# Rows of 12 chunks sent one by one by SyncE in the spread stage, and six groups in the maximum's ring

## The edit

In the spread stage the groups 4, 9 and 14 (12 chunks, 1536 rows) are no longer sent by GpSimd. Their rows go to a buffer of their own, `hand_rows`, and SyncE sends each row with a DMA whose address is a register; it loads the places 16 at a time from `nums`, to which TensorE and ScalarE turn them over at the start of the stage. In the maximum the ring has six groups in place of four. `fetch_row` is called nowhere.

```diff
--- before.py
+++ after.py
@@ -611,13 +611,27 @@
         skip_runtime_bounds_check_because="ends of buckets, or the spare columns behind them")[1]
 
 
+def send_row(nc, engine, queue, known, nums, p, row, table):
+
+    if p % 16 == 0:
+        known[:] = nc.values_load_multi_w_load_instructions(
+            nums[:, p:p + 16], engines=[engine], min_val=0, max_val=table.shape[0] - 1,
+            skip_runtime_bounds_check_because="sort_edges counts the places of all edges and holes")[1]
+    return queue.dma_start(table[bass.ds(known[p % 16], 1), :], row[p:p + 1, :])
+
+
 def spread_rows(nc, g, rec_dram, rows_dram):
 
     FIRST_COLS = SRING * BODY
+    by_hand = (4, 9, 14)
 
     with ExitStack() as ctx:
         m = Mem(nc, ctx, "spread")
         rows = m.sb("rows", [P, SRING * GRP, W_ROW])
+        hand_rows = m.sb("hand_rows", [P, len(by_hand), GRP, W_ROW])
+        nums = m.sb("nums", [GRP, len(by_hand), P], I32)
+        hand_out = [m.sem(f"hand_out_{n}") for n in by_hand]
+        turned, numbered = m.sem("turned"), m.sem("numbered")
         ring_place = m.sb("ring_place", [P, SRING * GRP], I32)
         ring_end = m.sb("ring_end", [P, SRING * GRP, RW])
         hot_b = m.sb("hot_b", [P, 4, GRP, P], BF16)
@@ -636,6 +650,9 @@
         def slot(r):
             return slice(r % SRING * GRP, (r % SRING + 1) * GRP)
 
+        def landings(n):
+            return 16 * GRP * sum(k % SRING == n % SRING and k not in by_hand for k in range(n))
+
         def in_full(turn_of):
             for i in range(SLOOPS):
                 turn_of(i, STURN)
@@ -648,16 +665,29 @@
         def _(sp):
             sp.dma_start(g.rec[0][:, 0:FIRST_COLS, :], rec_at[:, 0:FIRST_COLS, :]).then_inc(first_in, 16)
             sp.dma_start(g.rec[0][:, FIRST_COLS:CHP, :], rec_at[:, FIRST_COLS:CHP, :]).then_inc(rest_in, 16)
+            known = []
+            sp.wait_ge(numbered, 1)
+            for i, n in enumerate(by_hand):
+                sp.wait_ge(row_made, n + 4)
+                for q in range(GRP):
+                    for p in range(P):
+                        send_row(nc, mybir.EngineType.SP, sp, known, nums[q:q + 1, i, :], p, hand_rows[:, i, q, :],
+                                 rows_dram.ap()).then_inc(hand_out[i], 16)
+            for i in range(len(by_hand)):
+                sp.wait_ge(hand_out[i], 16 * GRP * P)
             for r in range(SRING):
-                sp.wait_ge(landed[r], 16 * GRP * ((total - r + SRING - 1) // SRING))
+                sp.wait_ge(landed[r], 16 * GRP * sum(k % SRING == r and k not in by_hand for k in range(total)))
 
         @block.scalar
         def _(act):
             def stage(i, r):
                 if beyond(i, r):
                     return
-                if not (isinstance(i, int) and i * STURN + r < SRING):
-                    act.wait_ge(landed[r % SRING], i * (16 * GRP * (STURN // SRING)) + 16 * GRP * (r // SRING))
+                n = i * STURN + r
+                if n >= SRING:
+                    act.wait_ge(landed[r % SRING], landings(n))
+                if n - SRING in by_hand:
+                    act.wait_ge(row_made, n - SRING + 4)
                 at = i * (STURN * GRP) + r * GRP
                 if at in (0, FIRST_COLS):
                     act.wait_ge(rest_in if at else first_in, 16)
@@ -679,6 +709,8 @@
             act.sem_inc(back, 2)
             for r in range(4):
                 stage(0, r)
+            act.wait_ge(turned, 1)
+            nc.scalar.copy(nums[:], p_r[0:GRP, 2, 0:len(by_hand), 0:P]).then_inc(numbered, 1)
             back_of(0, 0)
             in_full(turn_of)
 
@@ -695,8 +727,10 @@
 
             def make(i, r):
                 dve.wait_ge(gathered, i * STURN + (r + 5))
-                nc.vector.tensor_copy(rows[:, slot(r), D:D + 3], ring_end[:, slot(r), 4:7])
-                nc.vector.tensor_tensor(rows[:, slot(r), 0:D], p_r[:, r % 3, :, :],
+                n = i * STURN + r
+                made = hand_rows[:, by_hand.index(n), :, :] if n in by_hand else rows[:, slot(r), :]
+                nc.vector.tensor_copy(made[:, :, D:D + 3], ring_end[:, slot(r), 4:7])
+                nc.vector.tensor_tensor(made[:, :, 0:D], p_r[:, r % 3, :, :],
                                         ring_end[:, slot(r), 4].unsqueeze(2).broadcast_to([P, GRP, D]),
                                         ALU.mult).then_inc(row_made, 1)
 
@@ -710,6 +744,7 @@
 
             nc.vector.memset(g.acc2[:, 0, :], 0.0).then_inc(blank, 1)
             nc.vector.memset(rows[:, :, D + 3:W_ROW], 0.0)
+            nc.vector.memset(hand_rows[:, :, :, D + 3:W_ROW], 0.0)
             nc.vector.memset(g.acc[:, 0, :], 0.0)
             dve.sem_inc(row_made, 3)
             for r in range(3):
@@ -746,6 +781,11 @@
 
             tiles = []
             pe.sem_inc(gathered, 4)
+            pe.wait_ge(first_in, 16)
+            for k, n in enumerate(by_hand):
+                last = nc.tensor.transpose(p_r[0:GRP, 2, k, 0:P], g.rec[0][:, n * GRP:(n + 1) * GRP, 7], g.ident[:])
+            last.then_inc(turned, 1)
+            pe.wait_ge(numbered, 1)
             pe.wait_ge(blank, 1)
             turn_over(0, 0)
             in_full(turn_of)
@@ -754,12 +794,23 @@
         def _(pool):
             def turn_of(i, count):
                 for r in range(count):
+                    if i * STURN + r in by_hand:
+                        continue
                     pool.wait_ge(row_made, i * STURN + (r + 4))
                     for j in range(slot(r).start, slot(r).stop):
                         pool.indirect_dma_start(rows_dram.ap(), bass.IndirectOffsetOnAxis(
                             ap=ring_place[:, j:j + 1], axis=0), rows[:, j, :], None).then_inc(landed[r % SRING], 16)
 
             in_full(turn_of)
+
+
+def fetch_row(nc, engine, queue, known, nums, p, out, table):
...
 
 def both_sums(nc, g, h_dram, rows_dram):
@@ -1824,6 +1875,8 @@
 
 
     tail = LAST // 16 * 16
+    RING = 6
+    BODY = RING * GRP
     STRIPS = -(-CH // P)
     LEFT = CH - (STRIPS - 1) * P
     with ExitStack() as ctx:
```

More of the change, by code:

```diff
@@ L762, in _ @@
             in_full(turn_of)
+def fetch_row(nc, engine, queue, known, nums, p, out, table):
+    if p % 16 == 0:
+        known[:] = nc.values_load_multi_w_load_instructions(
+            nums[:, p:p + 16], engines=[engine], min_val=0, max_val=table.shape[0] - 1,
+            skip_runtime_bounds_check_because="sort_edges cuts the rows of all edges and holes off at the last one")[1]
+    return queue.dma_start(out[p:p + 1, :], table[bass.ds(known[p % 16], 1), :])
 def both_sums(nc, g, h_dram, rows_dram):
```

## The computation

```python
def _L0_gnn_ref(feat, src, dst, iw, ow, ...):
    h = (feat - mean) * jax.lax.rsqrt(var + EPS) * gamma + beta
    feat_in = h @ W_in + b_in
    feat_out = h @ W_out + b_out
    a_in = jax.ops.segment_sum(feat_in[src] * iw[:, None], dst, num_segments=N)
    a_out = jax.ops.segment_sum(feat_out[dst] * ow[:, None], src, num_segments=N)
...
def _L2_gnn_ref(x, edge_index, W, b_lin, att, b_conv):
...
    alpha = jax.nn.leaky_relu(s_i[dst] + s_j[src], 0.2)
    m = jax.ops.segment_max(alpha, dst, num_segments=n)
    a = jnp.exp(alpha - m[dst])
...
x = _layernorm(x + _L0_gnn_ref(...), axis=-1)
x = _layernorm(x + _L1_gnn_ref(...), axis=-1)
x = _layernorm(x + _L2_gnn_ref(...), axis=-1)
x = _layernorm(x + _L3_gnn_ref(...), axis=-1)
```

## Baseline

| | |
|---|---|
| time, median of 3 runs | 8585.55 us (8577.35 to 8589.08) |
| the profiled execution | 8590.87 us, span 8589.1 us |
| granted TensorE clock, mean | 0.746 of full speed |
| busy share of the span | PE 56%, PEld 35%, DVE 41%, ACT 20%, POOL 61% |
| software (indirect) DMA queue | 223616 packets, 552.46 MB |
| hardware DMA queue | 198274 packets, 480.43 MB |

### Profiler output for the unedited kernel

One profiled execution on the slowest core, in us unless ns is written; L12 is line 12 of the kernel. 1 busy time (PEld: TensorE's weight loads), 2 busy tenths in 40 slices (PEclk: granted clock), 3 DMA queues, 4 the chain that ended last, 5 costly groups with the idle time before them and its releaser, 6 DMA issues. The chain is left out here.

```text
span 8589.1 us, 69313 instructions
## 1 busy us (share of the span) xinstructions
PE 4830.2 (56%) x17029; PEld 2988.3 (35%) x17029; DVE 3561.4 (41%) x9205; ACT 1746.6 (20%) x7114; POOL 5245.7 (61%) x5610
## 2 busy tenths in 40 slices
PE   3202225555557777787455543777777876655544
PEld 1100014444445555544333332222223663333332
DVE  4201014333335555553222224444445776244445
ACT  0000001111123333311000003222223874100000
POOL 5677766666666666622666661666665882366665
PEclk6655557776778888897766666888788998766666
DMA  3001012222235655534333334666666884333333
GB/s 97 3 3 42 19 44 90 90 91 89 92 128 179 181 178 179 176 80 160 95 92 92 93 91 56 189 187 189 189 187 181 268 272 157 116 94 92 92 92 86
DMA packets 422270, 1037.18 MB, mean 121 GB/s; under 512 B 159965, under 2 KB 188161, under 8 KB 415235
## 3 DMA queue, kind: packets, MB, share of 16 engines
q0 software_dynamic: 223616, 552.46, 23.0%
q1 hardware_dynamic: 198274, 480.43, 17.5%
HBM read 716.22 MB, written 316.30 MB: 120 GB/s over the span
## 5 line engine op out<-in xcount | busy, mean ns | idle before, releaser
L942 POOL DMA_INDIRECT rel_rows<-relation_rows,rel_ring_row x1640 | 1557.2, 950 | 1199.7 <-ACT rel_ring_end L935 714.8
L954 PE MATMUL rel_sums<-rel_rows,rel_hot 128*128 128x256 f32 x3280 | 1192.5, 511 | 1170.4 <-issue 488.7
L954 PEld LDWEIGHTS rel_sums<-rel_rows,rel_hot 128*128 128x128 f32 x3280 | 790.0, 253 | 1573.8 <-issue 1025.6
L980 DVE TENSOR_TENSOR g_acc<-rel_sums,g_acc 128x256 f32 x1224 | 517.7, 423 | 1529.7 <-DMA records_by_dst<-g_big 642.8
L1927 POOL DMA_INDIRECT nmax_rows<-messages,nmax_ring_row x832 | 788.8, 948 | 568.8 <-ACT nmax_ring_row L1883 334.2
L759 POOL DMA_INDIRECT rows_by_src<-spread_rows,spread_ring_place x832 | 803.2, 965 | 456.4 <-issue 249.8
L836 POOL DMA_INDIRECT both_rows<-batch_normed,both_ring_row x832 | 791.4, 951 | 447.5 <-issue 228.2
L603 POOL DMA_INDIRECT records_by_dst<-sort_ring_rec,sort_ring_place x784 | 813.9, 1038 | 375.9 <-issue 248.0
L737 PE MATMUL spread_p_r<-g_big,spread_hot_t 128*128 x1664 | 624.2, 540 | 542.5 <-ACT spread_hot_t L672 272.8
L1975 DVE TENSOR_TENSOR g_big<-nmax_short,g_big 128x512 f32 x832 | 575.6, 692 | 644.7 <-PE nmax_short L1948 298.3
L1948 PE MATMUL nmax_short<-nmax_rows,g_ident_b 128*128 128x512 bf16 x2496 | 804.7, 438 | 0.0
(11 more groups left out here) (442 smaller groups left out, 6109.3 us busy)
## 6 DMA issues: line engine op xcount, KB each, us to landing
kept_rows<-nmax_rows SPq DMA_DIRECT2D x208, 536.0 KB
g_big<-kept_rows SPq DMA_DIRECT2D x208, 536.0 KB
both_out_rows<-rows_by_src SPq DMA_DIRECT2D x202, 520.0 KB
att_local_row<-local_of_edge SPq DMA_DIRECT2D x52, 512.0 KB
rel_rows<-relation_rows,rel_ring_row POOLq DMA_INDIRECT x1640
relation_rows<-mix_table SPq DMA_DIRECT2D x25, 1024.0 KB
relation_rows<-fin_table SPq DMA_DIRECT2D x25, 1024.0 KB, 3.9
rows_by_src<-spread_rows,spread_ring_place POOLq DMA_INDIRECT x832
```

The lines of the kernel that those rows point to most:

```text
L942: pool.indirect_dma_start(rows[:, j, 0:words], None, table, bass.IndirectOffsetOnAxis(ap=ring_row[:, j:j + 1], axis=0)).then_inc(landed[n ...
L954: last = nc.tensor.matmul(sums[:, unit % slots, 0:width], hot[:, j, :], rows[:, j, :], start=of == 0, stop=of == GRAIN[k] - 1)
L980: nc.vector.tensor_tensor(at, sums[:, unit % slots, 0:width], at, ALU.add).then_inc(added, 1)
```

## Timing with the edit

Change in run time: +3.0%.

The changed kernel takes 8837.4 us (median of 8 runs, 8823.1 to 8846.1) against 8585.5 us before: a ratio of 1.0295, 95% interval 1.0284 to 1.0307, or 252 us slower. The profiled execution has a span of 8839.3 us.

What follows compares the result with a forecast made beforehand. GpSimd, issuing one indirect DMA per chunk, was taken to mostly set the pace in both stages; 8585.5 - 13 (spread stage) - 95 (maximum) = about 8478 us, predicted as 8480 us, range 8395 to 8590.

Steps and rivals of the forecast that it cites:

- the price of a row: Spread stage: SyncE needs 0.74 us a row, 1140 us for 1536 rows, ending near 2405 us, just inside the stage.
- GpSimd's saving: Spread stage: three groups fewer for GpSimd, at most 3 x 5.9 = 18 us, taken as 13 us.
- The rival that I named: Spread stage: a row costs 0.95 us under load, the stage grows by 254 us, about 8745 us; slower had chance 0.19.
- SyncE's load price: Spread stage, part of a row's cost: 13 loads filled about 3.0 us, 0.23 us each.
- The ring's 95 us: Maximum: two more groups of slack save 95 us, half of GpSimd's 190 us wait for row numbers.

## Looking back

### Why the prediction was wrong

I forecast 8480 us; the kernel took 8837 us. The direction was wrong, and so were three steps: the price of a row, GpSimd's saving and the ring's.

**The main cause.** SyncE's train of 1536 rows took 1468 us, 1262.6 to 2730.1 us, and the stage's barrier waited for it: GpSimd was done at 2486 us, 15 us later than before, and stood at the barrier for 245 us, where it had stood 6 us before. The two, 15 and 239 us, are the whole loss of 252 us. With one group of the three given back to GpSimd the train ended at 2409 us, ahead of GpSimd, and the kernel took 8597.1 us, 15 us over the old time.

**The step that failed: the price of a row.** I took 0.74 us (0.51 us for the transfer, 0.23 us for the load of its place), from a stretch at 70 to 87 us in which SyncE sent with GpSimd silent, and had the train end at 2405 us, just inside the stage. Even for that state it was too much: alone SyncE needs 0.495 us (0.41 us for the row's three instructions, and 1.23 us for a load of 16 places), which would have ended the train near 1263 + 1536 x 0.495 = 2023 us. But beside GpSimd a row took 1.17 us on the mean, and this state was not in the stretch that I priced. Three runs say why:
- With a fill behind each of GpSimd's transfers, one every 2.2 us in place of 1.27 us, a row cost 0.50 us with all other engines at the same work, at two thirds of its pace. So it is how closely GpSimd's transfers follow each other.
- With GpSimd's rows cut to 64 bytes and the DMA engines busy 4% of the time, a row still cost 1.20 us. So it is not the bytes. Whether it is the issuing or the number of packets, two thirds of which were still made, stays open.
- With rows sent to fixed places, one instruction each in place of three, a row cost 0.50 us beside GpSimd at full pace. So it is each instruction that is held up, not each DMA; a MOVE between registers, 29 ns at the median, took up to 1407 ns.

**The rival that I named came out near the time (8745 us) for a wrong reason.** It had a row at 0.95 us under load, as 16 loads were to cost 6.97 us, and the train end near 2725 us; it ended at 2730 us. That is luck: 1.17 us beside GpSimd and 0.495 us behind it happen to come to 0.95 us over the whole train. In the kernel before, the loads of TensorE from 1245 to 2470 us, SyncE's loads at 70 to 87 us, and the timeline of TensorE and ScalarE in the gap of 6.97 us, which ends at 1792.07 us:

```profile
L1055 PEldq TENSOR_LOAD <-g_unit_tile x25: 1102/1297/1363, 1279.0 to 2414.9; - x25
...
L609 SPq TENSOR_LOAD <-sort_hole_at x2: 1187/2094/3002, 69.1 to 77.1; - x2
...
1784.71 0.39 PE L727 MATMUL spread_p_t<-g_ident_b,spread_hot_b 128*128 128x128 bf16 x4
...
1791.34 0.59 ACT L672 CAST spread_hot_t<-spread_p_t 128x512 f32<-128x512 bf16 x1 [4.29 <-DMA records_by_dst<-g_big]
```

That gap on TensorE was no load: its loads of 16 tile numbers took 1.30 us at the median in this stage, and none stands in that gap. TensorE waited there for ScalarE's copy, which started 6.2 us after the transposes that it copies and 4.3 us after ScalarE's own last instruction had ended. This fits that other engines are late while GpSimd sends, in the kernel before too. SyncE's load price came from the longer of two loads, 3.0 us; the other took 1.19 us. A gap that a view puts down to "issue" needs the instruction in it before it gets a price.

**GpSimd's saving, 13 us, had the wrong sign.** Freed of 12 chunks it ended 15 us later, as its waits for VectorE grew from 154 to 194 us in the same 1100 us (1300 to 2400 us; us, times, longest):

```profile
POOL rows_by_src L801 <- DVE spread_rows L733: 194.1, 45, 4.5
```

By the starts in the trace, 45 of VectorE's 181 groups in this stretch start more than 1 us after TensorE's products and VectorE's own last instruction are done (340 us in all), and each of GpSimd's 45 waits ends behind one of them. In the kernel before it is 59 of 184 (332 us), so this was there without SyncE's rows; with them GpSimd waits behind runs of 16 transfers, mostly 20 before, for about as long (4.3 and 4.7 us at the median). With rows to fixed places and all 832 chunks left to GpSimd it ended 20 us later: SyncE's train costs the stage more than three groups are worth. How it does so was not isolated.

**The ring's 95 us were 0.** From two more groups in the maximum's ring I expected 95 us; with the ring alone the ratio was 0.9999 (0.9990 to 1.0009). I had read GpSimd's wait of 141.9 us in 900 us as a lack of depth. But depth covers stalls only where the mean pace of those who empty the ring is faster than GpSimd's, and it was not: with six groups GpSimd waited 140.1 us in the same 900 us, and most of its runs were of 12 transfers, as with four. Nor was TensorE's work the limit; with two of four matmuls left out the transfers took 1190 us in place of 1209.5. The pause grew with the run of transfers ahead of it, 2.7 us behind 12 and 3.9 us behind 20 at the median. That the consumers are held up there as SyncE is in the spread stage, and as VectorE is late in it, fits this, but was not measured in the maximum; which instructions stand still there stays open.

The Trainium skill ("DMA: Bandwidth & Descriptors", section "Issuing engines are not separate DMA queues") says that issuing DMAs from several engines at once saves only the time that a sequencer takes to issue them. Here the issue time of three groups was not saved either, since GpSimd ended 15 us later; the DMA engines set no limit (the pace was the same at a busy share of 0.25 and of 0.04).

### What to carry to other kernels

Price work that is moved to an idle queue in the state in which it will run: beside the engines that are busy there, not from a quiet stretch. Then set its end against the barrier's other parties, since a train that ends late costs its whole tail (245 us here) while it can save at most what it takes off the other engine (three groups of 5.9 us, 18 us here). A deeper ring helps only where its consumers are faster on the mean; compare the pace of all stations before buying depth.

### What the runs showed of the hardware

- While GpSimd issues indirect transfers back to back (0.96 us each, 1.27 us apart), SyncE's instructions are held up more and more, in steps of about 0.70 us by the starts in the trace, until GpSimd pauses; a pause of 4.3 us clears it. At 2.2 us apart no such step is left. The cause of the steps was not found.
- VectorE then takes up TensorE's products up to 8.6 us after they are done (9.0 us in the kernel before). Whether VectorE or TensorE's signal is late was not told apart. Idle time of VectorE in this stage for which the profile finds no releaser ("remote") was 488.8 us in the changed kernel, 352.7 us in the kernel before, and 8.8 us with GpSimd's transfers 2.2 us apart.
- GpSimd's transfers then keep a mean pace of 1.43 to 1.52 us in these stages, with full rows or 64 bytes, ring of four or six, all matmuls or half.
- One load of 16 values from SBUF to SyncE's registers took 1.23 us, 0.08 us each. The Trainium skill ("Runtime: NRT & Kernel Launch", section "Instruction fetch mechanics") gives about 200 ns a register, bulk loads too. For these loads the measured time is the one to use.
